# First expert layer: third and fourth batch in one set of tiles of 128 rows

## The chip, the cores and the metric

The kernel runs on one core of one Trainium2 chip. The metric is the device time of one execution in microseconds, as the median of several runs. Lower is better.

## The reference, cut to what matters

The input is x, four batches of 1024 rows of 128 numbers. Four layers follow, each as x = x + layer(layernorm(x)): a first mixing layer, the expert layer, an attention with 16 heads of 8 numbers, and the expert layer again with the same weights. The change is in the expert layer, where it runs for the first time.

```python
logits = jnp.einsum('btd,ed->bte', x, router_w)          # 8 experts
top_vals, top_idx = jax.lax.top_k(logits, 2)
top_w = jax.nn.softmax(top_vals, axis=-1)
h = jnp.square(jax.nn.relu(jnp.einsum('nd,edh->enh', xf, w1)))   # 256 hidden
y = jnp.einsum('enh,ehd->end', h, w2)
out = jnp.einsum('nk,nkd->nd', w_f, y[idx_f, jnp.arange(N)[:, None]])
```

Each row needs the results of its two best experts alone, so the kernel sorts rows by expert.

## The kernel before

**A sparse expert layer, batch by batch.** For one batch the rows are normalised and routed (VectorE, with TensorE for logits and ranks). Each of its 2048 row copies (1024 rows, two experts) gets a place in a list in memory, xs, sorted by expert, in which every expert begins at a new tile of 128 rows. In the worst case that takes RT = 23 tiles a batch, (2 * 1024 + 8 * 127) // 128, and 23 are always computed. GpSimd scatters the rows there with 16 indirect DMAs (`send`, L536 to L548), each for 128 rows. SyncE loads the list in groups of four tiles (`load_lines`, L471 to L487): six groups a batch, the first of them once all 16 sends of the batch have landed (semaphore `sent`). The results go from SBUF to a second list, yd (`keep_lines`), and GpSimd fetches them back in the order of the rows with another 16 indirect DMAs (`fetch`, L550 to L555). For batches 0 and 1 VectorE adds them to x (`add_results`) while experts still run; for batches 2 and 3 GpSimd does it inside attention (`mix_block`, eight blocks in the second, third and fourth of the 16 rounds of attention).

**Pairs.** The unit of the expert stage is a pair of tiles: 12 pairs a batch, 48 in the layer, numbered s. `experts` of TensorE (L1744 to L1785) does for a pair: four transposes of a next group of tiles (`turn_lines`, L1704, in every even s, for the group that is used from pair s + 2), the first product (`lines_hidden`, L1715), the transposes of the pair before (`units_turned`, L1726), and the second product of the pair before that (`lines_result`, L1740). VectorE does relu (L1332), ScalarE the copies (L887), the square (L903) and the result's copy (L895). All engines run the same loop over s, each with its own list of side work by s. TensorE works through its program in order, so a `turn_lines` that waits for its load holds all that is behind it.

**Side work of the first layer.** Batches 0 and 1 are routed before the first pair. Batch 2 is routed beside pairs 0 to 7 and batch 3 beside pairs 5 to 20 (`routed_beside`, in 16 steps k; the last step writes `dest`, the places). Results of batch 0 are added at s = 25 to 28, then batch 0 is normalised for attention, its two blocks are turned by TensorE at s = 33 and 36 (L1546), copied by ScalarE (L805, L806), and GpSimd takes the low part of the copies (`low_part`, L579), which the projections need. The four projections of attention's first round are at s = 41, 43, 45 and 46; GpSimd splits each of them (`split_out`, L637 and L640, with two buffers), and the first pass of attention waits for all four.

**GpSimd's program** is one list in order. Around the change it reads: 16 sends of batch 2, 16 fetches of batch 0, 16 sends of batch 3, 8 fetches of batch 1, the two low parts, 8 fetches of batch 1, four splits, 16 fetches of batch 2, the four splits of the second round, `minus_max` (L667 to L669), `shift_queries` (L675), and then attention's rounds, with the 16 fetches of batch 3 in the first of them.

**Attention** has 16 rounds G of 16 steps (a batch and four heads each). A first pass (L1909) computes scores whose maxima VectorE takes (L1442), 13 steps ahead of the second pass, which computes scores again (L1896), their exponentials on ScalarE (L1008) and the product with the values (L1925). In each round GpSimd turns the maxima into a shift: `minus_max`, a transpose on TensorE (L1857), a copy on ScalarE (L983), and `shift_queries` on GpSimd, once for each half of the round. The shift of the second half of round G is taken by the scores of step 16 * G + 8, which TensorE issues one step ahead.

The lines of the GpSimd program that the change reorders, before:

```python
send(0, 2)
fetch_batch(0, 0)
send(0, 3)
fetch_start(0, 1)
for i in range(TPK):
    fetch(0, 1, i)
```

## Time and profile before

| what | us |
|---|---|
| median of 3 runs | 1194.58 |
| lowest and highest of them | 1182.59, 1196.61 |
| the profiled execution | 1197.72 |
| its span in the trace | 1195.9 |
| PE busy, DVE busy, ACT busy, POOL busy | 1045.5, 894.1, 766.4, 539.7 |

PE is TensorE's matmuls, PEld its weight loads, DVE VectorE, ACT ScalarE, POOL GpSimd, SP SyncE. Times in rows are microseconds from the start of the span, and L numbers are lines of the kernel before. Some 1.8 us of the profiled execution lie outside the span. The granted clock of TensorE is given as a share of 2.4 GHz, so 0.50 is 1.2 GHz.

### The profile page before, as it was taken

Reading aid. Unit: us, or ns where it says so; the run is one execution under the profiler, and the core shown is the slowest. Engines: PE = TensorE matmul, PEld = TensorE weight load, DVE = VectorE, ACT = ScalarE, POOL = GpSimd, SP = SyncE. Lnnn points to the kernel's source line nnn. Section 1 sums busy time; section 2 is a strip of 40 time slices with the busy share of each in tenths; the row PEclk is TensorE's granted clock in tenths of the full one; section 3 lists DMA queues with packets and bytes.
Section 4 is the critical chain, followed back from the end, with each engine's and each line's share of the span. In section 5 each row is a group of like instructions: output and inputs, shape, how many; then the busy total and the mean of one; then the engine's idle time right before and its main releaser. Section 6 shows DMA issues by size and latency. Waiting matters only on the chain.

```text
span 1195.9 us, 23924 instructions
## 1 busy us (share of the span) xinstructions
PE 1045.5 (87%) x8950; PEld 598.9 (50%) x8950; DVE 894.1 (75%) x1819; ACT 766.4 (64%) x1508; POOL 539.7 (45%) x626
## 2 busy tenths in 40 slices
PE   2853999987999999999999999999999999999980
PEld 1453899852343343343444443444443434599980
DVE  6478646378888899998888888888888994264442
ACT  3230344432788888877878888888888886344440
POOL 2026677668465444233422533423323205546775
PEclk9765999985899999998989999999999997699995
DMA  6522335421000000000000000000000001235543
GB/s 222 147 77 74 116 109 150 139 60 27 10 10 1 2 1 2 1 2 1 1 1 1 2 1 2 1 2 1 1 2 2 1 1 41 82 117 145 152 127 98
DMA packets 74862, 57.87 MB, mean 48 GB/s; under 512 B 7675, under 2 KB 68222, under 8 KB 74622
## 3 DMA queue, kind: packets, MB, share of 16 engines
q1 hardware_dynamic: 66558, 39.55, 11.2%
q0 software_dynamic: 8192, 16.79, 4.9%
q8 instruction: 74, 1.21, 0.4%
q14 instruction: 38, 0.31, 0.1%
HBM read 27.68 MB, written 28.57 MB: 47 GB/s over the span
## 4 chain that ended last, share of the span: by engine, by line
PE 65%; DVE 17%; POOL 5%; issue 5%; ACT 4%; DMA 2%; SPq 0%; POOLq 0%; DVEq 0%; ACTq 0%
PE acc L1925 18%; DVE mxp L1442 10%; PE six L1896 10%; PE six L1715 6%; PE misc L1896 5%; PE six L1726 3%; PE acc L1740 3%; PE six L1740 3%; POOL hbs L553 2%; ACT PB L1008 2%; POOL xs L547 2%; PE six L1704 2%; PE six L1636 2%; PE six L1862 2%; PE six L1672 1%
## 5 line engine op out<-in xcount | busy, mean ns | idle before, releaser
L1442 DVE TENSOR_REDUCE mxp<-six 128x2 f32<-128x1024 f32 x512 | 598.8, 1219 | 78.3 <-PE six L1909 75.6
L1008 ACT ACTIVATE PB<-six 128x512 f32<-128x512 f32 x675 | 381.5, 599 | 81.1 <-PE six L1896 45.4
L1925 PE MATMUL acc<-PB,Vg 128*32 128x256 f32 x4096 | 337.9, 403 | 15.4 <-ACT SC L995 15.4
L1896 PE MATMUL six<-Q,K 32*128 32x512 f32 x675 | 279.2, 510 | 0.1
L1909 PE MATMUL six<-K,Q 32*128 32x512 f32 x1024 | 263.7, 516 | 15.7 <-DVE mxp L1442 14.2
L1008 ACT ACTIVATE PB<-misc 128x512 f32<-128x512 f32 x349 | 208.6, 598 | 39.4 <-PE six L1896 25.8
L637 POOL TENSOR_TENSOR tr<-SC,cst 128x512 fp32r<-128x512 f32 x64 | 66.6, 1040 | 282.6 <-ACT SC L862 282.6
L1896 PEld LDWEIGHTS six<-Q,K 32*128 32x128 f32 x675 | 111.4, 186 | 149.5 <-ACT PB L1008 73.8
L1896 PE MATMUL misc<-Q,K 32*128 32x512 f32 x349 | 178.8, 512 | 0.0
L547 POOL DMA_INDIRECT xs<-hbs,dest x128 | 123.8, 967 | 82.8 <-DVE dest L1305 45.7
L1332 DVE TENSOR_SCALAR PB<-six 128x512 f32<-128x512 f32 x96 | 64.2, 669 | 129.6 <-PE six L1715 122.5
L1925 PEld LDWEIGHTS acc<-PB,Vg 128*32 128x32 f32 x4096 | 83.1, 109 | 144.2 <-issue 88.8
L903 ACT ACTIVATE PB<-six 128x512 f32<-128x512 f32 x96 | 55.7, 580 | 144.0 <-PE six L1726 143.9
L1909 PEld LDWEIGHTS six<-K,Q 32*128 32x128 f32 x1024 | 97.3, 188 | 29.9 <-DVE mxp L1442 27.8
L553 POOL DMA_INDIRECT hbs<-yd,dest x96 | 91.4, 952 | 35.5 <-issue 33.0
L1896 PEld LDWEIGHTS misc<-Q,K 32*128 32x128 f32 x349 | 65.3, 187 | 71.8 <-ACT PB L1008 41.8
L1715 PE MATMUL six<-w1s,VH 128*128 x368 | 97.1, 385 | 0.0
L1715 PEld LDWEIGHTS six<-w1s,VH 128*128 128x128 f32 x368 | 63.6, 194 | 4.9
L675 POOL TENSOR_TENSOR Q<-turned,Q 128x512 fp32r<-128x512 f32 x32 | 40.8, 1276 | 38.7 <-ACT turned L983 38.7
L1726 PE MATMUL six<-cst,PB 128*128 128x128 f32 x368 | 56.0, 273 | 1.4 <-DVE PB L1332 1.4
L667 POOL TENSOR_SCALAR SC<-mxc 128x16 fp32r<-128x16 f32 x32 | 8.6, 267 | 106.5 <-DVE mxc L1452 106.5
L1726 PEld LDWEIGHTS six<-cst,PB 128*128 128x128 f32 x368 | 46.0, 141 | 11.3 <-DVE PB L1332 1.9
(310 smaller groups left out, 1330.5 us busy)
## 6 DMA issues: line engine op xcount, KB each, us to landing
yd<-PB SPq DMA_DIRECT2D x40, 256.0 KB
xs<-turned SPq DMA_DIRECT2D x4, 1472.0 KB, 12.3
K<-xs SPq DMA_DIRECT2D x20, 256.0 KB, 4.4
Q<-xs SPq DMA_DIRECT2D x20, 256.0 KB, 3.6
x<-in_x SPq DMA_DIRECT2D x4, 512.0 KB, 6.7
SC<-in_w_om SPq DMA_DIRECT2D x1, 2048.0 KB, 12.4
xs<-hbs,dest POOLq DMA_INDIRECT x128, 2.2
out<-x SPq DMA_DIRECT2D x8, 256.0 KB, 3.4
```

Of the source, the lines that this page charges most:

```text
L547: pl.indirect_dma_start(xs[b], bass.IndirectOffsetOnAxis(ap=dest[:, b, k, i:i + 1], axis=0), hbs[:, b, i, :], None).then_inc(G_(f"sent{b}" ...
L553: pl.indirect_dma_start(lines_back[b][:, k, i, :], None, yd[b], bass.IndirectOffsetOnAxis(ap=dest[:, b, k, i:i + 1], axis=0)).then_inc(G_( ...
L637: pl.tensor_tensor(tr[:, task % 2, :], qf[:, task % 2, :], mask.broadcast_to([P, BLK]), ALU.mult).then_inc(G_("high_masked"), 1)
L1008: act.activation(PB[:, s % 3, j, :], scores, ACT.Exp).then_inc(G_("act_taken"), 1)
L1332: dve.tensor_scalar(rls[:, n % 2, 0:w], big[:, n % 2, 0:w], 0.0, None, ALU.max).then_inc(G_("rlp_done"), 1)
L1442: dve.reduce_max(dst, taken_slot("max", s, i).rearrange("p (a n) -> p a n", a=2), AX.X).then_inc(G_("max_taken"), 1)
L1715: ins = pe.matmul(big[:, n % 2, r % 2 * HID:(r % 2 + 1) * HID], hTs[:, group % 2, r % TG * P:(r % TG + 1) * P], w1s[:, ds(expert_at[b, r], ...
L1726: ins = pe.transpose(unit_bank[:, k * P:(k + 1) * P], rls[:, n % 2, k * P:(k + 1) * P], ident)
L1740: ins = pe.matmul(result_bank(group)[:, r % TG * D:(r % TG + 1) * D], sqs[:, n % 3, at:at + P], w2f[:, ds(expert_at[b, r] + c * D, D)], st ...
L1896: pe.matmul(bank, K[rows, G % NG, t * P:(t + 1) * P], Q[rows, G % NG, u * BLK:(u + 1) * BLK], start=True, stop=True).then_inc(G_("act_fill ...
L1909: ins = pe.matmul(slot[:, c * BLK:(c + 1) * BLK], Q[rows, G % NG, t * P:(t + 1) * P], K[rows, G % NG, th * BLK:(th + 1) * BLK], start=True ...
L1925: ins = pe.matmul(acc[RB * j:RB * (j + 1), n], Vg[:, G % 2, t, j, :], PB[:, s % 3, j, n], start=(t == 0 and half == 0), stop=(t == TPB - 1 ...
```

## The change

The first expert layer gets segments in place of batches: batch 0, batch 1, and batches 2 and 3 together. The two share one list: each expert's rows of batch 3 first fill the room that batch 2 left in that expert's last tile, and the rest goes into further tiles behind batch 2's. The shared list needs at most 39 tiles, where two lists take 46, so there are 20 pairs where there were 24, and 44 pairs in the layer. The second layer keeps four segments of one batch. With this come:

- Batch 3 is routed beside pairs 2 to 13, and its sends stand directly behind those of batch 2, ahead of the fetches of batch 0.
- The loads of the shared list wait for the sends of both batches. The first four groups go to one buffer, the other six to a second one.
- VectorE computes the room that batch 2 leaves (2 instructions more), the places of batch 3 from it (13 instructions for 8), and the experts of 39 tiles (one instruction more). Two small constants are written early.
- The 16 fetches of batch 2 leave the place between the splits of rounds 0 and 1 and stand where those of batch 3 stood, in attention's round G = 0. The 16 fetches of batch 3 move to round G = 1, 8 behind `minus_max` and 8 behind `shift_queries`. The eight mix blocks stand in G = 1 to 3, as 2, 3 and 3.
- The results of batch 0 are added at s = 27, 28, 30, 31, its blocks turned at s = 36 and 38, and the projections are at s = 40 to 43. The results of batch 1 are added at s = 39, 40, 42, 43, and its normalisation pieces all follow the last pair.

```diff
-RT = (2 * L + E * (P - 1)) // P
 TG = 4
-RGROUPS = -(-RT // TG)
-PAIRS = -(-RT // 2)
+
+Segment = namedtuple("Segment", "f batches tiles groups pairs group0 pair0")
+
+
+def tiles_for(batches):
+
+    return (2 * L * batches + E * (P - 1)) // P
+
+
+def lay_segments():
+
+    layers, group0, pair0 = [], 0, 0
+    for f, parts in enumerate((((0,), (1,), (2, 3)), ((0,), (1,), (2,), (3,)))):
+        layers.append([])
+        for batches in parts:
+            tiles = tiles_for(len(batches))
+            layers[f].append(Segment(f, batches, tiles, -(-tiles // TG), -(-tiles // 2), group0, pair0))
+            group0, pair0 = group0 + layers[f][-1].groups, pair0 + layers[f][-1].pairs
+    return layers
+
+
+LAYERS = lay_segments()
+MOST = tiles_for(2)
+SHARED = 16
+TURNED = (36, 38)
+PROJECTED = (40, 41, 42, 43)
...
+            table = ((0, 2, ((5,), (6,), (7, 8), (9,), (10, 11), (12, 13), (14,), (15,))),
+                     (2, 3, ((0,), (1,), (2,), (3,), (4,), (5,), (6, 7), (8, 9), (10, 11), (12, 13), (14,), (15,)))
+                     ) if f == 0 else (
+                     (-9, 2, tuple((k,) for k in range(16))), (7, 3, tuple((k,) for k in range(16))))
+            for first, b, steps in table:
+                for k in steps[s - first] if 0 <= s - first < len(steps) else ():
+                    yield b, k
...
+            def load_lines(seg, groups):
+
+                f, home = seg.f, seg.batches[0]
+                for b in seg.batches:
+                    sp.wait_ge(G_(f"sent{b}"), 16 * SEND * (f + 1))
+                for g in groups:
+                    if turned_before(seg, g):
+                        sp.wait_ge(G_("lines_turned"), turned_before(seg, g))
+                    if loads_before(seg, g):
+                        sp.wait_ge(G_(f"line{g}"), 16 * loads_before(seg, g))
+                    if f and home == 0 and g == 0:
                         sp.wait_ge(G_("act_filled"), AR["exp", STEP1 - STEPS - 1, HG - 1] + 1)
-                    if f and b == 0 and g == 4:
+                    if f and home == 0 and g == 4:
                         sp.wait_ge(G_("act_filled"), len(AR))
-                    t = slice(TG * g, min(RT, TG * (g + 1)))
-                    sp.dma_start(lines_in[b][:, t, :], xs[b].rearrange("(r p) d -> p r d", p=P)[:, t, :]
-                                 ).then_inc(G_(f"line{g}"), 16)
-
-            def keep_lines(f, b, g):
-                n = RGROUPS * sparse_index(f, b) + g
+                    t = group_tiles(seg, g)
+                    lines, r = lines_of(seg, t.start)
+                    sp.dma_start(lines[:, r:r + t.stop - t.start, :],
+                                 xs[home].rearrange("(r p) d -> p r d", p=P)[:, t, :]).then_inc(G_(f"line{g}"), 16)
...
-                load_lines(f, 0)
-                for m in range(RGROUPS * B):
-                    if m % RGROUPS == RGROUPS - 3 and m // RGROUPS + 1 < B:
-                        load_lines(f, m // RGROUPS + 1)
+                load_lines(LAYERS[f][0], range(LAYERS[f][0].groups))
+                groups = groups_of(f)
+                for m, (seg, g) in enumerate(groups):
+                    if g == seg.groups - 3 and m + 3 < len(groups):
+                        following = groups[m + 3][0]
+                        load_lines(following, range(min(following.groups, 6) if len(following.batches) == 1
+                                                    else SHARED // TG))
+                    if g == 0 and len(seg.batches) > 1:
+                        load_lines(seg, range(SHARED // TG, seg.groups))
                     if m:
-                        keep_lines(f, *divmod(m - 1, RGROUPS))
-                keep_lines(f, B - 1, RGROUPS - 1)
+                        keep_lines(*groups[m - 1])
+                keep_lines(*groups[-1])
...
             send(0, 2)
+            send(0, 3)
             fetch_batch(0, 0)
-            send(0, 3)
             fetch_start(0, 1)
...
-            fetch_batch(0, 2)
...
-            fetch_start(0, 3)
+            fetch_start(0, 2)
             for i in range(4):
-                fetch(0, 3, i)
+                fetch(0, 2, i)

             for G in range(GROUPS):
                 b, g = divmod(G, NG)
...
                 minus_max(G, 1)
                 if G == 0:
                     for i in range(4, 6):
+                        fetch(0, 2, i)
+                elif G == 1:
+                    fetch_start(0, 3)
+                    for i in range(TPK):
                         fetch(0, 3, i)
                 elif G < 4:
-                    mix_block(3 * G - 3)
+                    mix_block(3 * G - 4)
                 if G == NG + 2:
                     early_rows(1, 0)
                 if G + 2 < GROUPS:
...
                 if G + 2 < GROUPS:
                     split_out(G + 2, 2)
                 if 0 < G < 4:
-                    mix_block(3 * G - 2)
+                    mix_block(3 * G - 3)
...
                 if G == 0:
                     for i in range(6, TPB):
-                        fetch(0, 3, i)
+                        fetch(0, 2, i)
                     pl.wait_ge(G_("cbb_ready"), 1)
                     bias_block(0)
                     bias_block(1)
-                elif G < 3:
-                    mix_block(3 * G - 1)
+                elif G < 4:
+                    if G == 1:
+                        for i in range(TPK, TPB):
+                            fetch(0, 3, i)
+                    mix_block(3 * G - 2)
...
+            def room_left(f, b):
+
+                counts = route_bank(f, b)[:, 192:192 + E]
+                link(dve.tensor_tensor(behind[:], firstr[:], counts, ALU.add))
+                link(dve.scalar_tensor_tensor(out=room[:], in0=tilesf[:], scalar=float(P), in1=counts, op0=ALU.mult,
+                                              op1=ALU.subtract))
+
+            def joining_lines(f, b):
+
+                dve.wait_ge(G_("rank_done"), beside_index(f, b) + 1)
+                rank = route_bank(f, b)[:, 128:128 + TPB * E].rearrange("p (t e) -> p t e", e=E)
+
+                def over_tokens(v):
+                    return v[:].rearrange("p (o e) -> p o e", o=1).broadcast_to([P, TPB, E])
+
+                link(dve.tensor_tensor(move[:], route_bank(f, b)[:, 192:192 + E], room[:], ALU.subtract))
+                link(dve.tensor_scalar(tilesi[:], move[:], float(P - 1), None, ALU.add))
+                count_tiles(tilesi[:])
+                link(dve.reduce_sum(move[:], upsum[:], AX.X))
+                link(dve.tensor_scalar(ends_both[:, E:], move[:], ends[:, E - 1:E], None, ALU.add))
+                link(dve.tensor_tensor(move[:], ends_both[:, E:], tilesf[:], ALU.subtract))
+                link(dve.tensor_tensor(move[:], move[:], ends, ALU.subtract))
+                link(dve.tensor_tensor(over[:], rank, over_tokens(room), ALU.is_gt))
+                link(dve.tensor_tensor(over[:], over[:], over_tokens(move), ALU.mult))
+                link(dve.tensor_tensor(place[:], rank, over_tokens(behind), ALU.add))
+                link(dve.scalar_tensor_tensor(out=place[:], in0=over[:], scalar=float(P), in1=place[:], op0=ALU.mult,
+                                              op1=ALU.add))
...
+            def tile_experts(b, tiles, n):
+
+                past, sums = passed[:, 0:tiles, 0:n], tef[:, 0:tiles]
+                link(dve.tensor_tensor(past, counted[:, 0:tiles].rearrange("p (r o) -> p r o", o=1)
+                                       .broadcast_to([1, tiles, n]), ends_both[0:1, 0:n]
+                                       .rearrange("p (o e) -> p o e", o=1).broadcast_to([1, tiles, n]), ALU.is_ge))
+                link(dve.reduce_sum(sums, past, AX.X))
+                if n > E:
+                    link(dve.scalar_tensor_tensor(out=sums.rearrange("p (r o) -> p r o", o=1), in0=past[:, :, E - 1:E],
+                                                  scalar=-float(E), in1=sums.rearrange("p (r o) -> p r o", o=1),
+                                                  op0=ALU.mult, op1=ALU.add))
...
-                    for batch, added in ((0, (25, 26, 27, 28)), (1, (38, 39, 45, 46))):
+                    for batch, added in ((0, (27, 28, 30, 31)), (1, (39, 40, 42, 43))):
...
-                    if s in (32, 35):
-                        ln_norm(2, (s - 32) // 3)
+                    if s + 1 in TURNED:
+                        ln_norm(2, TURNED.index(s + 1))
                 if f == 0:
-                    norm_pieces(1, 1)
-                    norm_pieces(1, 2)
+                    for i in range(3):
+                        norm_pieces(1, i)
...
-                    if not f and s in (33, 36):
-                        if s == 36:
+                    if not f and s in TURNED:
+                        if s == TURNED[1]:
                             pe.wait_ge(*h_copied(2, 0))
-                        ln_transpose(2, (s - 33) // 3, misc[:]).then_inc(G_("lnt_done"), 1)
-                    elif not f and s in (41, 43, 45, 46):
-                        task = (41, 43, 45, 46).index(s)
+                        ln_transpose(2, TURNED.index(s), misc[:]).then_inc(G_("lnt_done"), 1)
+                    elif not f and s in PROJECTED:
+                        task = PROJECTED.index(s)
```

**GpSimd, first expert layer, from the sends of batch 1 to the first split.** xs1, xs2, xs3 are the lists of rows, yd0, yd1, yd2 those of results; L547 is a send, L553 a fetch, L579 a low part. Before:

```order
L547 DMA xs1<-hbs,dest 2944x128 x16
L606 MEMSET Vg 128x2048
L608 MEMSET Vg 128x64
L547 DMA xs2<-hbs,dest 2944x128 x16
L553 DMA hbs<-yd0,dest 128x128 x16
L547 DMA xs3<-hbs,dest 2944x128 x16
L553 DMA SC<-yd1,dest 128x128 x8
L579 TENSOR_TENSOR hTl<-VH,hTh 128x512 x2
L553 DMA SC<-yd1,dest 128x128 x8
L637 TENSOR_TENSOR tr<-SC,cst 128x512
```

Now (L613 is a send, L619 a fetch, L645 a low part):

```order
L613 DMA xs1<-hbs,dest 2944x128 x16
L672 MEMSET Vg 128x2048
L674 MEMSET Vg 128x64
L613 DMA xs2<-hbs,dest 4992x128 x32
L619 DMA hbs<-yd0,dest 128x128 x16
L619 DMA SC<-yd1,dest 128x128 x8
L645 TENSOR_TENSOR hTl<-VH,hTh 128x512 x2
L619 DMA SC<-yd1,dest 128x128 x8
L703 TENSOR_TENSOR tr<-SC,cst 128x512
```

Batch 3's 16 sends have moved ahead of batch 0's 16 fetches and go to batch 2's list; the two low parts still stand between the halves of batch 1's fetches.

**ScalarE, end of the first expert layer, from the copies of the second turned block to the projections.** L805 and L806 are the copies, L903 is the square of a pair, L862 the copy of a projection. Before:

```order
L805 ACTIVATE VH<-misc 128x512
L806 ACTIVATE hTh<-misc 128x512
L903 ACTIVATE PB<-six 128x512
L895 ACTIVATE PB<-six 128x384
L887 ACTIVATE VH<-six 128x512
L903 ACTIVATE PB<-six 128x512 x2
L895 ACTIVATE PB<-acc 128x512
L887 ACTIVATE VH<-six 128x512
L903 ACTIVATE PB<-six 128x512 x2
L895 ACTIVATE PB<-six 128x512
L862 ACTIVATE SC<-misc,bqk 128x512
```

Now (L878 and L879 are the copies, L976 the square, L935 the copy of a projection):

```order
L878 ACTIVATE VH<-misc 128x512
L879 ACTIVATE hTh<-misc 128x512
L976 ACTIVATE PB<-six 128x512
L968 ACTIVATE PB<-acc 128x512
L960 ACTIVATE VH<-six 128x384
L976 ACTIVATE PB<-six 128x512
L935 ACTIVATE SC<-misc,bqk 128x512
L976 ACTIVATE PB<-six 128x512
L968 ACTIVATE PB<-six 128x512
L935 ACTIVATE SC<-misc,small 128x512
L976 ACTIVATE PB<-six 128x512
L935 ACTIVATE SC<-misc,bqk 128x512
```

Between the copies and the first projection stand two squares where there were five, and between the projections one each.

**GpSimd, attention, round G = 1, from the second half's maxima to the second half's shift.** L667 to L669 turn the maxima, L653 and L655 are a mix block, L675 shifts the queries. Before:

```order
L667 TENSOR_SCALAR SC<-mxc 128x16
L668 TENSOR_TENSOR mxr<-mxc,SC 128x16
L669 TENSOR_SCALAR SC<-mxr 128x16
L653 TENSOR_TENSOR hbs<-hbs,pw 128x512
L655 TENSOR_TENSOR x<-x,hbs 128x512
L637 TENSOR_TENSOR tr<-SC,cst 128x512
L640 TENSOR_TENSOR Q<-SC,tr 128x512
L675 TENSOR_TENSOR Q<-turned,Q 128x512
```

Now (L733 to L735 turn the maxima, L619 is a fetch, L741 shifts the queries):

```order
L733 TENSOR_SCALAR SC<-mxc 128x16
L734 TENSOR_TENSOR mxr<-mxc,SC 128x16
L735 TENSOR_SCALAR SC<-mxr 128x16
L619 DMA hbs<-yd2,dest 128x128 x8
L703 TENSOR_TENSOR tr<-SC,cst 128x512
L706 TENSOR_TENSOR Q<-SC,tr 128x512
L741 TENSOR_TENSOR Q<-turned,Q 128x512
```

Eight fetches stand where a mix block stood, ahead of a split and of the shift.

## Rows read from the trace of the kernel before

**Rows 1.** The page's chain that ended last: shares of the span by engine.

```profile
PE 65%; DVE 17%; POOL 5%; issue 5%; ACT 4%; DMA 2%; SPq 0%; POOLq 0%; DVEq 0%; ACTq 0%
```

**Rows 2.** Timeline of POOL: start, length, instruction [idle before it <- what ended it].

```profile
146.16 0.96 POOL L547 DMA_INDIRECT xs<-hbs,dest  x1 [5.03 <-DVE dest L1305]
...
165.11 0.96 POOL L547 DMA_INDIRECT xs<-hbs,dest  x1 [0.30 <-issue]
...
207.69 0.96 POOL L547 DMA_INDIRECT xs<-hbs,dest  x1 [0.30 <-issue]
...
223.64 1.27 POOL L579 TENSOR_TENSOR hTl<-VH,hTh 128x512 fp32r<-128x512 f32 x1 [3.63 <-ACT hTh L806]
...
252.40 0.98 POOL L553 DMA_INDIRECT hbs<-yd,dest  x1
...
271.19 0.95 POOL L553 DMA_INDIRECT hbs<-yd,dest  x1 [0.30 <-issue]
...
273.18 1.06 POOL L637 TENSOR_TENSOR tr<-SC,cst 128x512 fp32r<-128x512 f32 x1
...
282.58 0.28 POOL L667 TENSOR_SCALAR SC<-mxc 128x16 fp32r<-128x16 f32 x1
```

**Rows 3.** The chain that ended last, in order of time: start, length, what.

```profile
207.69 2.23 DMA xs<-hbs,dest
209.94 2.92 DMA Q<-xs
```

**Rows 4.** Timeline of PE, columns as in rows 2.

```profile
183.56 0.60 PE L1704 MATMUL six<-cst,K 128*128 128x128 f32 x4
...
197.39 1.03 PE L1715 MATMUL six<-w1s,VH 128*128 x4
...
202.22 1.03 PE L1715 MATMUL six<-w1s,VH 128*128 x4
...
211.33 0.60 PE L1546 MATMUL misc<-cst,hb 128*128 128x128 f32 x4
...
220.05 0.60 PE L1546 MATMUL misc<-cst,hb 128*128 128x128 f32 x4
...
252.39 0.50 PE L1909 MATMUL six<-K,Q 32*128 32x512 f32 x4 [1.27 <-POOL Q L640]
...
283.57 1.12 PE L1857 MATMUL six<-cst,SC 128*128 128x128 f32 x4 [2.58 <-POOL SC L669]
```

**Rows 5.** Timeline of DVE at the start of attention.

```profile
248.50 1.63 DVE L1200 BATCH_NORM_STATS2 st<-x 128x6 f32<-128x128 f32 x8
...
253.93 4.62 DVE L1442 TENSOR_REDUCE mxp<-six 128x2 f32<-128x1024 f32 x4
259.90 4.66 DVE L1442 TENSOR_REDUCE mxp<-six 128x2 f32<-128x1024 f32 x4 [1.36 <-PE six L1909]
```

**Rows 6.** Busy time in windows of 5 us: engines, then PE's granted clock, DMA share, GB/s.

```profile
65.00:70.00 5.00, 0.48 (x2) 0.29 (x2) 4.35 (x21) 2.08 (x15) 1.06 (x1) 0.86 0.51 146
...
120.00:125.00 5.00, 4.31 (x17) 3.38 (x16) 3.39 (x12) 1.25 (x3) 3.81 (x4) 0.68 0.31 99
...
305.00:310.00 5.00, 4.91 (x39) 1.83 (x37) 2.93 (x3) 3.47 (x8) 2.73 (x3) 0.75 0.06 17
```

**Rows 7.** Timeline of POOL in attention's round G = 1, to round 2's second maxima.

```profile
347.13 1.04 POOL L653 TENSOR_TENSOR hbs<-hbs,pw 128x512 f32<-128x512 f32 x1
...
354.67 1.28 POOL L675 TENSOR_TENSOR Q<-turned,Q 128x512 fp32r<-128x512 f32 x1 [0.38 <-ACT turned L983]
...
377.44 1.28 POOL L675 TENSOR_TENSOR Q<-turned,Q 128x512 fp32r<-128x512 f32 x1 [0.43 <-ACT turned L983]
...
390.59 0.27 POOL L667 TENSOR_SCALAR SC<-mxc 128x16 fp32r<-128x16 f32 x1 [2.53 <-DVE mxc L1452]
```

**Rows 8.** Timeline of PE in the same round.

```profile
353.24 0.63 PE L1857 MATMUL six<-cst,SC 128*128 128x128 f32 x4
...
359.51 0.50 PE L1909 MATMUL six<-K,Q 32*128 32x512 f32 x2 [0.28 <-DVE mxp L1442]
```

271 lines of the change are left out of this document (147 added, 124 removed).

## The prediction

> **What bounds the kernel now.** I read the chain of waits first: by its shares TensorE sets two thirds of the span and VectorE a sixth [rows 1], and attention, which the change hardly touches, holds most of that. So I looked at the stretch from 146 to 300 us alone, in the timelines of POOL, PE and DVE, with the chain beside them. The reader is to see three things there.
>
> First, up to 250 us PE computes pairs of tiles nearly without a gap, at 4.83 us for two pairs (197.39 to 202.22), 2.415 each [rows 4]. Only the loads of a batch can hold it: they follow the last send, by 2.23 us of landing and 2.92 us of loading [rows 3].
>
> Second, POOL's list is long. 16 sends take 20.2 us (one each 1.263, from 146.16 to 165.11), and so do 16 fetches (1.253 each, 252.40 to 271.19) [rows 2]. In before the list has slack at its end: its second low part runs at 223.64, 28.8 us ahead of the first pass [rows 2, 4].
>
> Third, attention opens at 252.39 with the first pass, and from 253.93 VectorE's maxima set the pace [rows 4, 5]. One thing holds them: the transpose of the first shift waits 2.58 us for POOL (L1857 at 283.57), whose maxima step L667 comes late at 282.58 because 16 fetches and four splits stand ahead of it [rows 2, 4].
>
> **The change part by part.** Four pairs go: 4 x 2.415 = 9.7 us of PE's work. The question is whether they were on the path.
>
> *Where the shared list begins.* The sends of both batches now stand in one row. Batch 2's places come as before; in front of them VectorE has two more short instructions and a rows' normalisation moved up, for which it has gaps, so I put the first send at 146.65 for 146.16. Then 31 x 1.263 = 39.2 us and 0.45 for the slower sends beside stores give 186.25 for the last issue; the landing (2.23) and the load (2.92) make 191.4 for the first transposes of the shared list, and PE's program has these at s = 22, which before came at 183.56 [rows 2 to 4]. This holds if batch 3's places are there when batch 2's sends end, at 167; batch 3 is routed in the same steps as batch 2, some 22 us behind its first transposes at about 145, so just in time. A delay between 0 and 2.2 us; I take 0. VectorE's longer arithmetic for the places lies in the same gaps between relus. PE arrives at s = 22 at about 185 (the routing of batch 3 is done by s = 13, and eight bare pairs follow) and waits some 6 us, which it did not do before.
>
> *From there to attention.* In before, from 183.56 to the transposes of the first attention block at the end of s = 33 (211.33) there are 12 pairs in 27.8 us [rows 4]. Now the second block's transposes stand at the end of s = 38, 17 pairs on: 27.8 + 5 x 2.415 + 0.4 for the first block's = 40.3, so at 191.4 + 40.3 = 231.7; the small pairs fall otherwise, I take 232.1. From such transposes to the low part took 3.6 us (220.05 to 223.64), so the low part runs at 235.7 to 237.0. And here POOL's order decides: eight fetches stand behind the low parts (7 x 1.253 + 0.95 = 9.7 us), and the four splits behind these (9.4 us, as from 273.18 to 282.58) [rows 2]: 237.2 + 9.7 + 9.4 = 256.3. The first pass can begin at 256.5, for 252.39. VectorE has its own chain to the same point: the last fetch of batch 1 is issued at 246 and lands, like a send, 2.2 us later, then come an addition, the last relu, another addition and the normalisation, which took 5.4 us (248.50 to 253.93) [rows 5]: about 256. So maxima begin at 257.0 for 253.93: **+3.1 us**. PE's own end, four pairs shorter, is at 254 and decides nothing. The saved pairs are spent on the wait at s = 22, and the low parts, which stood 11 pairs ahead of the end, now stand five ahead.
>
> *The clock.* After PE's last dense work at 64 us the granted clock fell to 1.2 GHz within the window 65 to 70 (mean 0.86, PE busy 0.48 us in it) [rows 6]. So in a wait of 6 us it can fall, and pairs then start at half speed. At the expert stage's own start the clock is back inside the window 120 to 125 (mean 0.68, so 3.2 us of it at half, with PE busy) [rows 6], which costs 1.6 us there and some more ahead of it. Bounds: 0, if it doesn't fall, and 8.5, half of the 17 us that it was low after 290 (up to the window 305 to 310, mean 0.75) [rows 6]. I take the nearest row, the same stage: **+2.0**. The Trainium skill's page "TensorE: Matmul & The Clock Gate", section "HAM oscillation — how this bites in real kernels", says that a wait for data between groups of matmuls gates the clock down and each group starts cold; by that rule this cost comes for certain, and the fall in the window after 65 us agrees.
>
> *Attention's opening.* With the splits last, PE is nearly idle ahead of the first pass and may open it at half clock. In before VectorE waited 1.36 us for PE there, after its first four maxima [rows 5]. Bounds 0 and 2.7, twice that; I take one more such wait, **+1.4**.
>
> *The fetches between the splits go.* POOL then reaches the first shift as soon as its maxima are merged, ahead of PE's transpose. What is late next is PE itself: **-2.6**. Bounds 0 (if another wait takes the place) and -3.
>
> *The fetches in attention.* Round 0 keeps 16, of batch 2 for batch 3. In round 1 eight now stand where a mix block of 2.4 us stood, at 347.13: 10 us, so to 357.2, then a split of 2.3 and the shift (1.28): done at 360.8 for 355.95 [rows 7]. The scores that need it are two steps and a half behind the transpose at 353.24, at about 359.5 [rows 8]. The cover, 3.6 us of slack, is gone: **+1.3**, bounds 0 and 3.5. The second eight follow the shift at 377.44; they end at 388.8, a mix block (2.4), a split (2.3) and a copy of values (0.6) follow, and the maxima step that stood at 390.59 begins at 394.1, 3.5 us later. In round 1 the same step began some 7 us ahead of its transpose (a mix block at 347.13 follows it, the transpose is at 353.24) [rows 7, 8], so I take 0, bounds 0 and 1.
>
> *The sum.* 3.1 + 2.0 + 1.4 - 2.6 + 1.3 = +5.2 us. On the profiled execution that is 1197.72 + 5.2 = 1202.9. This execution lies 3.1 us above the median of the runs shown, which I take as the base: 1194.58 + 5.2 = **1199.8 us**.
>
> **The rivals.**
>
> *The saving arrives.* The four pairs (9.7) and the late shift (2.6) come through, as they would if the sends ended before PE gets to s = 22 and POOL's end had slack as before: 1194.58 - 12.3 = 1182.3. For it: POOL's chain is the only thing in the way. Against it: 32 sends at 1.263 cannot end by 183 when they begin at 146.
>
> *The clock stays down.* PE's wait at s = 22 lets the clock fall and the stage doesn't win it back. At half clock a pair costs 2.4 us more, and up to 22 pairs follow: up to 53 us, so 1194.58 + 3.2 + 53 = 1250.8 if it never came back. It decides (2% is 24 us, about what a measurement of this kernel can tell from no change) from 9 pairs at half clock on, beside the 5.2 above without its own 2.0: 1194.58 + 3.2 + 9 x 2.4 = 1219.4, and more with each pair. For it: the low stretch of 17 us up to 307. Against it: that stretch is attention's, with matmuls over 32 rows, and the expert stage's own start won the clock back at once [rows 6].
>
> *Attention pays for the fetches in full.* Both groups of eight push each round's shift: 2 x 10 us, less one mix block of 2.4, in place of 1.3: 1194.58 + 3.9 + 17.6 = 1216.1. For it: POOL is in order and the shift stands behind them. Against it: the second group has the slack worked out above.
>
> **How the numbers follow.** The forecast gets 0.82, the arriving saving 0.09, the clock 0.03, the full price of the fetches 0.06. The forecast's own range adds the bounds: from 3.1 + 0 + 0 - 3 + 0 = 0.1 up to 3.1 + 2.2 (batch 3's places) + 8.5 + 2.7 + 0 + 4.5 = 21, that is 1194.7 to 1215.6. The runs of one kernel lie 12 us below to 2 us above their median; with these and most of the first rival I say 1184 to 1212. Faster by over 2% would need twice the first rival: 0.02. Slower by over 2% takes the clock and a part of the fetches' price: 0.05. The rest, 0.93, is within 2%.
>
> **What would show it.** In the profile after: a wait of PE at the first transposes of the shared list (about 185 to 191.4), with the last send issued at 186; a clock of 0.50 for a few us behind it; the low parts at 231 and 236, with POOL idle ahead of the first and eight fetches behind the second; the first pass at 256 to 259; no wait at the first L1857; a wait of PE or ScalarE of 1 to 3 us about 107 us behind the first pass, for the shift. The forecast is wrong if PE doesn't wait at s = 22, or if the first pass begins before 252: then the low parts or the sends were faster than their rows say.

## The result, and the profile after

The changed kernel took 1210.75 us (median of 10 runs, 1200.39 to 1218.26), the kernel before 1196.88 beside it (10 runs, 1182.59 to 1201.07): a ratio of 1.0138, 95% interval 1.0088 to 1.0188, or 10.5 to 22.5 us slower on that 1196.88. The forecast was 5.2 us slower. The direction was right, the sum less than half.

The profiled execution of the changed kernel took 1200.73 us, 10 below its own median. Executions of one kernel come with or without some 35 us at half clock at the end of attention, worth about 12 us; this one came without, and by their times 8 of the 10 runs before and 9 of the 10 changed ones came with it. The windows show it (columns as in rows 6); first the kernel before:

```profile
1005.00:1010.00 5.00, 5.00 (x30) 1.97 (x26) 0.80 (x5) 2.37 (x5) 3.78 (x5) 0.50 0.17 56
1030.00:1035.00 5.00, 5.00 (x29) 2.74 (x27) 0.00 (x0) 2.17 (x4) 3.78 (x5) 0.50 0.15 52
```

and the changed kernel, here, beside batch 3's routing (150 to 155) and at the two places where TensorE now waits:

```profile
150.00:155.00 5.00, 4.67 (x23) 4.03 (x23) 0.69 (x1) 1.09 (x2) 3.78 (x5) 0.69 0.18 60
...
190.00:195.00 5.00, 1.75 (x6) 1.59 (x7) 0.00 (x0) 0.00 (x0) 3.78 (x5) 0.57 0.72 213
195.00:200.00 5.00, 5.00 (x32) 4.61 (x31) 1.12 (x2) 2.17 (x4) 3.78 (x5) 0.75 0.66 193
...
365.00:370.00 5.00, 1.60 (x16) 0.70 (x12) 5.00 (x6) 1.80 (x4) 3.03 (x3) 0.82 0.07 16
370.00:375.00 5.00, 5.00 (x30) 1.77 (x27) 3.06 (x3) 2.37 (x4) 0.32 (x1) 0.50 0.00 0
...
1005.00:1010.00 5.00, 4.91 (x49) 2.07 (x52) 4.77 (x28) 4.68 (x10) 2.11 (x2) 1.00 0.00 0
```

So the two spans (1195.9 and 1198.9 us) can't be subtracted. I compare points ahead of that stretch, counted from the first transposes of the expert layer's tiles, which start at 117.06 before and 115.72 after (115.72 to 119.31 in all executions here: the part ahead of the experts is not the same from one to the next). The points are VectorE's merged maxima (mxc, L1452 before, L1576 after), two for each round of attention.

The chain that ended last keeps its shares nearly as in rows 1, with VectorE's a little larger, and between the last send and the first shared tiles it holds a landing and a load as in rows 3:

```profile
PE 63%; DVE 20%; issue 5%; ACT 4%; POOL 4%; DMA 2%; SPq 0%; POOLq 0%; DVEq 0%; ACTq 0%
```

```profile
187.82 2.22 DMA xs<-hbs,dest
190.10 3.10 DMA K<-xs
```

The changed kernel's PE timeline, which answers to rows 4 and 8:

```profile
185.87 1.06 PE L1864 MATMUL six<-w2s,PB 128*128 x8
193.25 1.12 PE L1830 MATMUL six<-cst,K 128*128 128x128 f32 x4 [6.32 <-DMA K<-xs]
194.16 1.91 PE L1840 MATMUL six<-w1s,VH 128*128 x4
...
197.99 0.60 PE L1840 MATMUL six<-w1s,VH 128*128 x2
...
257.19 0.69 PE L1851 MATMUL six<-cst,PB 128*128 128x128 f32 x2 [2.37 <-DVE PB L1457]
...
261.96 0.80 PE L2033 MATMUL six<-K,Q 32*128 32x512 f32 x4 [1.53 <-POOL Q L706]
...
291.36 1.11 PE L1981 MATMUL six<-cst,SC 128*128 128x128 f32 x4
...
369.63 0.79 PE L2033 MATMUL six<-K,Q 32*128 32x512 f32 x2 [3.40 <-DVE mxp L1566]
```

TensorE waits 6.32 us for the shared list, opens attention at 261.96 (252.39 before), no longer waits at the first shift's transpose (2.58 us before), and waits 3.40 us in G=1, where rows 8 show 0.28.

POOL's timeline, which answers to rows 2 and 7:

```profile
146.73 0.96 POOL L613 DMA_INDIRECT xs<-hbs,dest  x1 [6.71 <-DVE dest L1422]
168.58 1.26 POOL L613 DMA_INDIRECT xs<-hbs,dest  x1 [1.95 <-DVE dest L1422]
187.82 0.96 POOL L613 DMA_INDIRECT xs<-hbs,dest  x1 [0.30 <-issue]
...
234.29 1.27 POOL L645 TENSOR_TENSOR hTl<-VH,hTh 128x512 fp32r<-128x512 f32 x1 [10.67 <-ACT hTh L879]
239.55 1.27 POOL L645 TENSOR_TENSOR hTl<-VH,hTh 128x512 fp32r<-128x512 f32 x1 [3.99 <-ACT hTh L879]
240.97 0.96 POOL L619 DMA_INDIRECT SC<-yd,dest  x1 [0.15 <-issue]
...
259.44 1.04 POOL L703 TENSOR_TENSOR tr<-SC,cst 128x512 fp32r<-128x512 f32 x1 [1.57 <-ACT SC L935]
...
354.69 1.01 POOL L619 DMA_INDIRECT hbs<-yd,dest  x1 [0.49 <-issue]
...
366.84 1.27 POOL L741 TENSOR_TENSOR Q<-turned,Q 128x512 fp32r<-128x512 f32 x1
```

POOL stands idle for 10.67 us ahead of the low parts, with eight fetches of batch 1 behind them. And VectorE's, which answers to rows 5:

```profile
252.22 4.46 DVE L1444 SCALAR_TENSOR_TENSOR x<-SC,pw,x 128x128 f32<-128x128 f32 x4 [5.13 <-DMA SC<-yd,dest]
...
264.16 4.62 DVE L1566 TENSOR_REDUCE mxp<-six 128x2 f32<-128x1024 f32 x4
...
353.01 0.17 DVE L1576 TENSOR_TENSOR mxc<-mxp 128x16 f32<-128x16 f32 x1
...
364.25 4.19 DVE L1136 TENSOR_SCALAR hb<-x,mv,rs 128x128 f32<-128x128 f32 x4
368.37 3.47 DVE L1566 TENSOR_REDUCE mxp<-six 128x2 f32<-128x1024 f32 x3
...
380.52 0.17 DVE L1576 TENSOR_TENSOR mxc<-mxp 128x16 f32<-128x16 f32 x1
```

All kernels, in us. First maxima, fourth and fifth merged maxima are counted from the first tiles' transposes; "step" is from the fourth to the fifth, which holds the fetches of G=1. The last column compares with the kernel before as it ran in the same session, whose median went from 1186.82 to 1197.75 between sessions; the other columns are one profiled execution each.

| kernel | first tiles at | first maxima | fourth merged | step | fifth merged | time to before (95%) |
|---|---|---|---|---|---|---|
| before | 117.06 | 136.9 | 228.9 | 22.2 | 251.1 | 1 |
| changed | 115.72 | 148.4 | 237.3 | 27.5 | 264.8 | 1.0138 (1.0088 to 1.0188) |
| e11, the same again | 117.02 | 148.0 | 234.5 | 27.1 | 261.6 | 1.0123 (1.0058 to 1.0189) |
| e1, fetches behind the shift | 118.42 | 148.6 | 237.4 | 22.2 | 259.6 | 1.0095 (1.0054 to 1.0135) |
| e4, normalisation earlier | 118.65 | 147.4 | 236.4 | 26.7 | 263.1 | 1.0172 (1.0146 to 1.0198) |
| e2, fetches ahead of low parts | 118.32 | 142.4 | 229.8 | 27.8 | 257.6 | 1.018 (1.0152 to 1.0208) |
| e3, e1 and e2 | 117.93 | 142.3 | 229.7 | 22.2 | 251.9 | 1.0055 (1.0018 to 1.0093) |
| e5, e3 and the tail earlier | 118.66 | 141.2 | 227.1 | 22.2 | 249.3 | 1.0004 (0.9971 to 1.0038) |
| e6, places earlier | 119.31 | 146.0 | 235.6 | 26.8 | 262.4 | 1.0101 (1.0065 to 1.0138) |
| e7, TensorE filled | 117.03 | 146.1 | 235.9 | 26.7 | 262.6 | 1.0094 (1.0062 to 1.0126) |
| e8, before, fetches late | 117.63 | 137.5 | 223.4 | 27.6 | 251.1 | 1.0055 (1.0032 to 1.0078) |
| e9, e5 and e6 | 118.92 | 138.8 | 227.8 | 22.2 | 250.0 | 1.0004 (0.9967 to 1.0041) |
| e10, e9 filled | 118.61 | 136.8 | 224.2 | 22.2 | 246.4 | 0.9951 (0.9910 to 0.9993) |

Counted so, the changed kernel is 11.5 us late at its first maxima, 8.4 at the fourth merged maxima and 13.7 at the fifth, 10.5 when run again. So at the fifth merged maxima single executions of one kernel differ by some 3 us; the first maxima (148.4 and 148.0) and the step (27.5 and 27.1) agree within 0.4. From the fifth to the last merged maxima takes 616.2 us before, 619.8 in the changed kernel and 616.2 in e11, and 614.9 to 622.2 over all of them: in these executions nothing more shows there that belongs to the change.

### The profile page after: what moved, and what is told of

Same layout as the page of the kernel before. It is cut to its first block, busy times and chain, and to the rows that moved or that the text cites. A ratio compares the mean times of both kernels' runs of the same rounds, so it can differ in the third digit from the quotient of the medians.

```text
span 1198.9 us, 23774 instructions
## 1 busy us (share of the span) xinstructions
PE 1040.8 (87%) x8887; PEld 593.5 (50%) x8887; DVE 900.0 (75%) x1825; ACT 762.5 (64%) x1500; POOL 539.6 (45%) x626
## 4 chain that ended last, share of the span: by engine, by line
PE 63%; DVE 20%; issue 5%; ACT 4%; POOL 4%; DMA 2%; SPq 0%; POOLq 0%; DVEq 0%; ACTq 0%
PE acc L2049 18%; DVE mxp L1566 11%; PE six L2020 10%; PE six L1840 5%; PE misc L2020 5%; PE acc L1864 3%; PE six L1851 3%; POOL xs L613 2%; ACT PB L1081 2%; PE six L1864 2%; PE six L1761 2%; PE six L1830 2%; PE six L2033 2%; PE six L1986 2%; POOL hbs L619 1%
## 5 line engine op out<-in xcount | busy, mean ns | idle before, releaser
L2033 PE MATMUL six<-K,Q 32*128 32x512 f32 x1024 | 267.2, 524 | 16.7 <-DVE mxp L1566 14.8
L2020 PEld LDWEIGHTS six<-Q,K 32*128 32x128 f32 x675 | 111.2, 186 | 148.4 <-ACT PB L1081 71.8
L613 POOL DMA_INDIRECT xs<-hbs,dest x128 | 123.7, 967 | 74.2 <-DVE dest L1422 37.4
L1457 DVE TENSOR_SCALAR PB<-six 128x512 f32<-128x512 f32 x92 | 61.6, 671 | 124.0 <-PE six L1840 113.2
L976 ACT ACTIVATE PB<-six 128x512 f32<-128x512 f32 x92 | 53.5, 581 | 155.7 <-PE six L1851 155.7
L619 POOL DMA_INDIRECT hbs<-yd,dest x96 | 91.5, 953 | 32.8 <-issue 27.8
L741 POOL TENSOR_TENSOR Q<-turned,Q 128x512 fp32r<-128x512 f32 x32 | 40.8, 1274 | 41.1 <-ACT turned L1056 41.1
L733 POOL TENSOR_SCALAR SC<-mxc 128x16 fp32r<-128x16 f32 x32 | 8.6, 268 | 106.8 <-DVE mxc L1576 106.8
```

The source lines that it names most:

```text
L613: pl.indirect_dma_start(xs[home], bass.IndirectOffsetOnAxis(ap=dest[:, b, k, i:i + 1], axis=0), hbs[:, b, i, :], None).then_inc(G_(f"sent{ ...
L619: pl.indirect_dma_start(lines_back[b][:, k, i, :], None, yd[segment_of(f, b).batches[0]], bass.IndirectOffsetOnAxis(ap=dest[:, b, k, i:i + ...
L1457: dve.tensor_scalar(rls[:, n % 2, 0:w], big[:, n % 2, 0:w], 0.0, None, ALU.max).then_inc(G_("rlp_done"), 1)
L2020: pe.matmul(bank, K[rows, G % NG, t * P:(t + 1) * P], Q[rows, G % NG, u * BLK:(u + 1) * BLK], start=True, stop=True).then_inc(G_("act_fill ...
L2033: ins = pe.matmul(slot[:, c * BLK:(c + 1) * BLK], Q[rows, G % NG, t * P:(t + 1) * P], K[rows, G % NG, th * BLK:(th + 1) * BLK], start=True ...
```

## The experiments

**The fetches of G=1.** Kernel e1 moves them behind the shift:

```diff
-                elif G == 1:
-                    fetch_start(0, 3)
-                    for i in range(TPK):
-                        fetch(0, 3, i)
-                elif G < 4:
+                elif 1 < G < 4:
                     mix_block(3 * G - 4)
...
                 shift_queries(G, 1)
+                if G == 1:
+                    fetch_start(0, 3)
+                    for i in range(TPK):
+                        fetch(0, 3, i)
```

> The changed kernel, with batch 3's first eight fetches in G=1 moved from behind minus_max(1,1) to behind shift_queries(1,1). Theory (GpSimd's fetches push the split and the shift 10 us back, onto VectorE's normalisation): VectorE's four L1136 instructions fall from 4.19 us to about 1.1, the 3.40 us TensorE wait behind 366.2 goes, the clock stays at 1.00 through 370 to 375, and the distance of the two merged maxima of that step falls from 27.5 us (353.0 to 380.5) to the 22.2 of the kernel before: about 5 us less than the changed kernel, some 1205.5 against 1210.7. Rival (the fetches in this step cost nothing, the clock swings there by itself): the distance stays above 26 us and the time stays at 1210.

The step is 22.2 us, as before the change. PE, POOL and DVE of e1 in that place:

```profile
369.32 0.50 PE L2033 MATMUL six<-K,Q 32*128 32x512 f32 x2 [0.29 <-DVE mxp L1566]
```

```profile
364.47 1.27 POOL L741 TENSOR_TENSOR Q<-turned,Q 128x512 fp32r<-128x512 f32 x1 [0.42 <-ACT turned L1056]
```

```profile
367.03 1.22 DVE L1136 TENSOR_SCALAR hb<-x,mv,rs 128x128 f32<-128x128 f32 x4
```

The shift runs as soon as ScalarE has copied, the normalisation takes 1.22 us and the wait is 0.29. The eight fetches in front of the shift cost the 5.3 us. The ratio, 1.0095, lies below the changed kernel's 1.0138, though their intervals overlap.

In the changed kernel the wait names VectorE, whose normalisation took 4.19 us. Kernel e4 leaves the fetches and moves the normalisation:

```diff
-                if 0 <= G < GROUPS - NG and g < 2 and kk == 6:
+                if 0 <= G < GROUPS - NG and g < 2 and kk == (4 if G == 1 else 6):
```

> The changed kernel, with VectorE's normalisation of block 3 in G=1 two steps earlier (kk 4, not 6), while GpSimd issues fetches; the fetches stay ahead of the shift. Theory (VectorE's L1136 instructions got in only between GpSimd's split and shift instructions, and TensorE waited for the maxima behind them): the four take about 1.1 us, TensorE's 3.40 us wait shrinks to 0 to 1.6, what the shift itself is late (it ends at 368.1, TensorE comes to its scores at about 366.5): 2 to 5 us less than the changed kernel, 1206 to 1209. Rival (the shift alone is what TensorE waited for): the wait stays at 3 us or more, before a score at L2020, and the time stays at 1210.

Half of that came true. The normalisation beside fetches takes 1.21 us, and what is left is the shift, though with a wait of 2.00 us and not 0 to 1.6, as PE's timeline and the windows of e4 show:

```profile
370.29 0.57 PE L2020 MATMUL misc<-Q,K 32*128 32x512 f32 x1 [2.00 <-POOL Q L741]
```

```profile
365.00:370.00 5.00, 3.29 (x36) 1.20 (x35) 4.77 (x5) 3.76 (x8) 4.59 (x5) 1.00 0.13 30
370.00:375.00 5.00, 4.71 (x24) 1.71 (x24) 1.22 (x1) 2.37 (x4) 0.15 (x1) 0.55 0.00 0
375.00:380.00 5.00, 4.42 (x44) 1.60 (x40) 3.58 (x3) 3.49 (x7) 4.58 (x4) 0.77 0.00 0
```

But the step is 26.7 us: only 0.8 less than 27.5, although the wait fell by 1.4. Behind a wait of 2.00 us the granted clock still falls, to 0.55 and 0.77 in the next two windows, and the step loses 4.5 us, 2.5 more than the wait. My 2 to 5 us were wrong, since I had priced the wait without what follows it, and the whole time shows no gain (1.0172).

**The tail of the expert layer.** Kernel e2 uses POOL's idle time:

```diff
-            low_part(2, 0)
-            low_part(2, 1)
             for i in range(TPK, TPB):
                 fetch(0, 1, i)
+            low_part(2, 0)
+            low_part(2, 1)
```

> The changed kernel, with batch 1's last eight fetches ahead of the two low parts on GpSimd, in the 10.7 us in which it stood idle. Theory (the opening is late because these fetches begin at 240.97, behind the second low part): they run 223.7 to 233.7, the batch 1 additions wait for no DMA and take 1.1 us and not 4.46, the splits begin at about 244.5, the first pass starts at about 252 to 254 and not at 261.96, the first scores some 5 to 8 us earlier than 296.88: 5 to 8 us less than the changed kernel, 1203 to 1206. Rival (ScalarE's outputs of the projections hold the splits, GpSimd is only in time with them): the first pass comes no earlier than 258, and the time falls by under 3 us.

The first maxima come 6.0 us earlier, the fourth merged ones 7.5. The size is the theory's, the place is not: the first pass starts at 259.60, 141.3 us behind the first tiles' transposes (the theory's 252 to 254 are 136.3 to 138.3 on this count, the rival's 258 is 142.3), since POOL now waits for ScalarE, which is the rival's reason:

```profile
242.15 1.27 POOL L645 TENSOR_TENSOR hTl<-VH,hTh 128x512 fp32r<-128x512 f32 x1 [3.99 <-ACT hTh L879]
247.16 1.04 POOL L703 TENSOR_TENSOR tr<-SC,cst 128x512 fp32r<-128x512 f32 x1 [3.74 <-ACT SC L935]
```

Four of VectorE's additions take 1.13 us and not 4.46, and wait for no transfer:

```profile
249.62 1.13 DVE L1444 SCALAR_TENSOR_TENSOR x<-SC,pw,x 128x128 f32<-128x128 f32 x4
```

The measured time doesn't show the gain: its runs (1205.29 to 1210.26) stood beside runs of before whose median was 1186.82. Kernel e3 has both edits.

> Both moves in one kernel. Theory (two separate losses, one ahead of attention and one in G=1): the gains add, 10 to 13 us less than the changed kernel, 1198 to 1201, within 4 us of the kernel before. Rival (the time behind the opening is set by the clock alone, and moves by what the throttle grants): no sum can be read, e3 lies no lower than the better of the two by itself.

Against the changed kernel the fifth merged maxima gain 5.2 us in e1, 7.2 in e2 and 12.9 in e3 (2.0, 3.9 and 9.6 against its second execution). The firmer sign is that e3 has both gains at their places, the first maxima of e2 (142.3) and the step of e1 (22.2): the two losses are separate and add. The ratio of 1.0055 is still above 1, by 2 to 11 us.

Kernel e5 draws the rest of the tail forward as well:

```diff
-TURNED = (36, 38)
-PROJECTED = (40, 41, 42, 43)
+TURNED = (35, 37)
+PROJECTED = (39, 40, 41, 42)
...
-                    for batch, added in ((0, (27, 28, 30, 31)), (1, (39, 40, 42, 43))):
+                    for batch, added in ((0, (27, 28, 30, 31)), (1, (37, 38, 39, 40))):
...
-                if f == 0:
-                    for i in range(3):
-                        norm_pieces(1, i)
```

> The kernel with both fetch moves, and the first layer's tail drawn forward: block 0 and 1 turned at pairs 35 and 37 (before: 36, 38), projected at 39 to 42 (40 to 43), batch 1 added at pairs 37 to 40 (39, 40, 42, 43), its three pieces of normalisation beside pairs 41 to 43 and not behind the last pair. Theory (behind the fetches, what holds the first maxima is VectorE's 5.3 us of pieces that end at 260.25, and the fourth split that ends at 259.0): the first maxima come at about 257 and not at 260.25, 3 us less than with both fetch moves. Rival (TensorE's last pair ends at 256.4 and the opening runs at half clock from there, DVE-bound, whatever comes first): the first scores move by under 1 us.

The first maxima gain 1.2 us on e3, not 3, and the fifth merged ones 2.6. VectorE now waits 2.07 us for the first pass, where its own pieces had held it:

```profile
259.81 4.62 DVE L1563 TENSOR_REDUCE mxp<-six 128x2 f32<-128x1024 f32 x4 [2.07 <-PE six L2030]
```

What sets the first pass now is the chain of projections, each waiting for ScalarE to empty the one before.

**The wait for the shared list.** Kernel e6 lets VectorE work out batch 3's first lines one pair earlier:

```diff
-                     (2, 3, ((0,), (1,), (2,), (3,), (4,), (5,), (6, 7), (8, 9), (10, 11), (12, 13), (14,), (15,)))
+                     (2, 3, ((0,), (1,), (2,), (3,), (4,), (5,), (6, 7), (8, 9), (10, 11), (12, 13, 14), (15,)))
```

> The changed kernel, with batch 3's first lines worked out by VectorE beside pair 13 of the first layer rather than pair 14 (k 14 with 12 and 13, k 15 one pair on alone). Theory (the 6.32 us wait at the first shared tiles is the 32 sends, 40 us at GpSimd's pace, plus 1.95 us in which GpSimd waited for batch 3's places): that 1.95 us wait goes, the first transposes of the shared list start at about 191.4 and not 193.25, TensorE's wait there is 3.5 to 4.5 us (the pair beside them is held up to 1 us). About 2 us less. Rival (the loads behind the last send, not the sends, set it): 193 stays.

POOL and PE of e6:

```profile
170.44 1.19 POOL L613 DMA_INDIRECT xs<-hbs,dest  x1 [0.30 <-DVE dest L1422]
```

```profile
195.03 1.12 PE L1830 MATMUL six<-cst,K 128*128 128x128 f32 x4 [3.53 <-DMA K<-xs]
```

POOL's 1.95 us are 0.30, and the transposes start 75.7 us behind the first tiles', against 77.5: 1.8 us earlier. (The 191.4 of the expectation is 75.7 on this count.) The first maxima come 2.5 us earlier (2.1 against the second execution). Batch 3's places had been late.

Kernel e7 keeps TensorE busy ahead of the same wait:

```diff
+                if len(seg.batches) > 1 and g == 0:
+                    for i in range(44):
+                        pe.transpose(misc[:, i % 4 * P:(i % 4 + 1) * P], ident, ident)
                 pe.wait_ge(G_(f"line{g}"), 16 * (loads_before(seg, g) + 1))
```

> The changed kernel, with 44 transposes of the identity into an unused PSUM bank ahead of the wait for the first shared tiles (about 5 us of TensorE work that nothing reads; the output is unchanged). Theory (the pairs behind the wait cost about 2.1 us more because TensorE idled ahead of them and was granted half clock): the granted clock is 1.00 through 190 to 200, the four transposes and the pair behind them take 2.7 us and not 4.7, all behind it comes 2 us earlier. Rival (the slow pair is the refilled pipeline: VectorE and ScalarE start from empty, the clock is not what counts): the pair still takes over 4 us.

PE and the windows of e7:

```profile
187.60 4.97 PE L1827 MATMUL misc<-cst 128*128 128x128 f32 x44
193.97 0.66 PE L1833 MATMUL six<-cst,K 128*128 128x128 f32 x4 [1.40 <-DMA K<-xs]
...
196.91 0.69 PE L1843 MATMUL six<-w1s,VH 128*128 x2
```

```profile
190.00:195.00 5.00, 3.60 (x31) 3.31 (x30) 0.00 (x0) 0.00 (x0) 3.78 (x5) 1.00 0.56 162
195.00:200.00 5.00, 4.92 (x37) 4.45 (x36) 1.11 (x2) 2.17 (x4) 3.78 (x5) 1.00 0.91 261
```

The clock stays at 1.00, and the transposes and their pair take 2.94 us (193.97 to 196.91) where they took 4.74 (193.25 to 197.99). The slow pair was the clock, 1.8 us of it; the refilled pipeline is ruled out, since VectorE and ScalarE start from empty here too. At the fifth merged maxima the gains of e6 and e7 can't be told from the spread: 262.4 and 262.6, between the 264.8 and 261.6 of the changed kernel.

**The fetches without the sharing.** Kernel e8 is the kernel before with the late fetches alone; the mix blocks and the pieces of batch 3's normalisation that need them come later too, as in the change:

```diff
-            fetch_batch(0, 2)
             pl.memset(MX, 0.0).then_inc(G_("mx_zeroed"), 1)
...
-            fetch_start(0, 3)
+            fetch_start(0, 2)
...
+                elif G == 1:
+                    fetch_start(0, 3)
+                    for i in range(TPK):
+                        fetch(0, 3, i)
                 elif G < 4:
-                    mix_block(3 * G - 3)
+                    mix_block(3 * G - 4)
```

> The kernel before with the late fetches alone: 46 tiles and the separate lists of before, batch 2 fetched in G=0 and batch 3 in G=1, the mixes shifted as in the change. Theory (the late fetches give 2.6 to 4.2 us at the opening, where the round-1 splits no longer wait behind 16 fetches, and take 4.4 to 5.3 us in G=1, a wait of 2 us or more and the clock that falls behind it): the first merged maxima of G=1 come 3 to 4 us earlier than before, the step from 368 to 390 stretches to 26.5 to 27.5 us, and the whole lies 0 to 2 us above the kernel before. Rival (the stretch in G=1 belongs to the later opening of the changed kernel, not to the fetches): that step stays at 22.2 us and the whole is 3 to 4 us faster than before.

The fourth merged maxima come 5.5 us earlier than before, the step is 27.6 us, and the fifth stand at 251.1 in both. TensorE's wait in G=1 is there as well:

```profile
357.69 0.80 PE L1916 MATMUL six<-K,Q 32*128 32x512 f32 x2 [3.37 <-DVE mxp L1448]
```

So the late fetches give at the opening about what they take in G=1, whether tiles are shared or not. Behind that point this execution lost another 3.3 us up to the last maxima, no more than the 3.6 us by which the changed kernel's two executions differ there, and the whole is 1.0055 and not 1.000 to 1.002: that part stays open.

**A version with all moves.** Kernel e9 is e5 with the edit of e6; e10 adds the filler, with 24 transposes for 44.

> All moves that do no extra work: the eight fetches of G=1 behind the shift, batch 1's last eight fetches ahead of the low parts, the tail drawn forward, batch 3's places one pair earlier. Theory (each term has a place of its own): counted from the first tiles' transposes, the fifth merged maxima, 251.1 us in the kernel before and 264.8 in the changed one, come at 247 (249.2 with the first three moves, less 1.9 to 2.5): 3 to 4 us less than the kernel before, 13 to 17 less than the changed kernel. Rival (the opening is bound by VectorE's maxima at half clock, what comes earlier ahead of it is lost): 249 or more, and no faster than the kernel with three moves.

The first maxima gain 2.4 us on e5, and the opening loses them again: the fifth merged maxima stand at 250.0. That was the rival's bound. In the windows its clock is below 0.80 from 260 to 310, in e5 from 260 to 305.

> The same with 24 transposes of the identity (2.7 us of TensorE work that nothing reads; the output is unchanged) ahead of the wait for the first shared tiles, which is 3.5 us long here. Theory: the clock stays at 1.00 behind the wait, the fifth merged maxima come at about 245 (2 us less than without them): 5 to 6 us less than the kernel before. Rival (the projections' chain through ScalarE sets the first pass, not TensorE's time of arrival): under 1 us.

The clock ahead of and behind the wait stays at 1.00:

```profile
190.00:195.00 5.00, 3.58 (x31) 3.29 (x30) 0.00 (x0) 0.00 (x0) 3.78 (x5) 1.00 0.69 194
195.00:200.00 5.00, 5.00 (x40) 4.65 (x39) 1.18 (x3) 2.17 (x4) 3.78 (x5) 1.00 0.84 225
```

The first maxima come 2.0 us ahead of e9, as predicted. The fifth merged maxima are at 246.4, 3.6 us ahead of e9 and 4.7 ahead of the kernel before, in one execution each. At 0.9951 (0.9910 to 0.9993) e10 is the only kernel here that comes out ahead of both, and by little: the medians of all runs, 1192.26 and 1196.6 for the kernel before, make 0.9964, and the changed kernel beside it took 1208.41.

> The changed kernel again. Theory (its first profiled execution came without the 35 us at half clock at the end of attention that the profiled execution of the kernel before shows, which hid about 12 us of its loss): counted from the first tiles' transposes, the fifth merged maxima come again at 263 to 266; from the last merged maxima to the end it is about 211 us with that stretch and about 199 without, and most executions have it. Rival (the opening's loss was an accident of that one execution): the fifth maxima come at under 258.

261.6 for 263 to 266, so the loss at this point varies by 3 us, with the clock in the opening: in the window 305 to 310 it is 0.73 here and was 0.50 in the first execution. The first maxima (148.0 for 148.4) and the step (27.1 for 27.5) are the same again. From the last maxima to the end it took 211.2 us, with the stretch at half clock; the first profiled execution took 198.6.

## Why the prediction came out too low

**The wait at s = 22 held**, its length partly by luck. PE waits 6.32 us (some 6 predicted), and most of the four pairs saved is spent there. But both ends of the wait came some 3 us later than I put them: PE arrives 71.2 us behind the first tiles' transposes and not 67.9, after a stretch beside batch 3's routing at a clock of 0.69 (1.00 in the kernel before). *Batch 3's places, delay taken as 0*, is the first step that failed: POOL waited 1.95 us for them, inside the bound of 2.2. With batch 2's own first send later than I put it (31.0 us behind the first tiles' transposes and not 29.6), the transposes start 77.5 us behind the first tiles' and not 74.3: 3.2 us more. Of these e6 won back 1.8.

**The clock behind the wait held**: +2.0 predicted, 1.8 by e7. The Trainium skill's page "TensorE: Matmul & The Clock Gate", section "HAM oscillation — how this bites in real kernels", has each group of matmuls start cold behind a wait for data, in an example whose waits are longer than e4's. In e4 a wait of 2.00 us was enough (0.55 in the window behind it), so here the measurement goes further than the example. I had priced the clock for one wait of the two. The bound of 8.5 beside this term was read too short: in the kernel before the windows from 255 to 310 are all below 1.00, not 17 us alone.

**The tail, +3.1, was too small.** The order was right (idle, low parts, fetches, splits), and the low part's end is where the late transposes and the clock ahead of it put it: 237.0 + 1.85 + 2.0 = 240.85, measured 240.82. But two things behind it were left out. The fourth split waited 1.57 us for ScalarE, whose square of the last pair stood behind VectorE's relu and that behind four additions that took 4.46 us; and VectorE's normalisation of batch 1 ended at 264.16, 2.2 us behind the first pass and not 0.5. Together 3.3 us. I had added up VectorE's chain with the additions' usual length and let it end just in time.

**The opening, +1.4 and -2.6, was better than said.** From the first maxima to the fourth merged ones it takes 88.9 us for 92.1 before: 3.2 us gained, and 5.6 in e11, for 1.2 predicted. The wait at the first shift's transpose is gone, as predicted, and VectorE's one more wait for PE measured 0.88 us (1.4 predicted).

**The fetches of G=1, +1.3 with a bound of 3.5, were the largest miss**: 5.3 us. The mechanism was named rightly; e1 removes all of it by moving these eight instructions. The shift alone makes TensorE wait 2.0 us (e4), not far from 1.3. What the sum lacked is the clock that falls behind even so short a wait (2.5 us more in e4), and that POOL's delayed split and shift now lay on VectorE's normalisation (4.19 us for 1.11), which made the wait 3.40. For the latter, the Trainium skill's page "SBUF — State Buffer", section "Who interferes with whom", says that a VectorE instruction in its two-port mode and a GpSimd instruction exclude each other for the whole of the one that came first. The trace fits this: 4.19 us for four instructions beside the split and the shift, 1.21 and 1.22 beside fetches (e4, e1); in which mode they ran it does not show.

The terms at the fifth merged maxima: 5.2 predicted, plus 3.2 (places), 3.3 (tail), 4.0 (G=1), less 2.0 (opening) and 0.2 (clock) is 13.5, measured 13.7 (10.5 in e11, whose opening gained 5.6) and 10.5 to 22.5 in the whole. Of the prediction's own signs it missed the low parts at 231 and 236 (234.3 and 239.6), the first pass at 256 to 259 (261.96) and the wait of 1 to 3 us in G=1 (3.40). Of the rivals "the saving arrives" fell with the 6.32 us, "the clock stays down" with pairs at full speed from 198 on, and "attention pays for the fetches in full" was partly right about the first eight (5.3 us of its 7.6) and wrong about the second eight, which caused no wait.

Open is what decides whether an execution has the half clock at attention's end, and whether the sharing changes how often.

## What to carry to other kernels

A stretch of TensorE work that is removed is worth only what the transfer behind it allows; work out when that transfer can start, with the queue that issues it, before counting the work. A new wait of TensorE costs more than its length when the engine was dense ahead of it, since the pace behind it falls as well: in this kernel 1 to 2.5 us more, and not in step with its length (2.5 behind 2.00 us, 1.9 behind 3.40, 1.1 behind the 3.53 of e6, 1.8 behind 6.32). Fill a wait that can't be avoided. On an engine that runs in order, put transfers whose data are ready into its idle time ahead of the instruction that waits, and behind whatever others wait for: two such moves of eight fetches each won back 6.0 us at the first maxima and 5.3 in the step of G=1.

## What the runs showed of the hardware

- A wait of 2.00 us, in a stretch at full clock, was followed by a granted clock of 0.55 and 0.77 in the next two windows of the profile (e4); behind waits of 0.29 (e1) and 1.40 us (e7) it stayed at 1.00.
- 44 transposes that nothing reads, ahead of a wait for a load, kept the clock at 1.00 across it (e7: 1.40 us of waiting were left), and 24 were enough in e10 (1.42 us left, 1.00 in both windows from 190 to 200).
- Four of VectorE's normalising instructions take 1.11 us beside an idle GpSimd, 1.21 and 1.22 beside its issue of transfers, and 4.19 beside its arithmetic; four additions take 1.13 beside an idle GpSimd and 4.46 beside its splits.
- For some 35 us at the end of attention TensorE can run at half clock while busy in all of each window, in one execution of a kernel and not in the next.
